# First unit in columns of 128, chunk 0 weights in a row, second block's x asked for later

**Trace summary.** One profiled execution on the slowest core, in us unless ns is written; L12 is line 12 of the kernel. 1 busy time (PEld: TensorE's weight loads), 2 busy tenths in 40 slices (PEclk: granted clock), 3 DMA queues, 4 the chain that ended last, 5 costly groups with the idle time before them and its releaser, 6 DMA issues.

```text
span 524.2 us, 8115 instructions; the slowest of 8 cores (521.4 to 524.2 us)
## 1 busy us (share of the span) xinstructions
PE 513.5 (98%) x2584; PEld 244.4 (47%) x2584; DVE 269.3 (51%) x366; ACT 185.2 (35%) x289; POOL 193.0 (37%) x293
## 2 busy tenths in 40 slices
PE   7999899999999999999999999999999999999997
PEld 7644464444444444444444444444444444444443
DVE  4436644554436554684365767678644743641023
ACT  3521421322124613323513424263624624721311
POOL 3932222344331222231212343373255435435431
PEclk9999999999999999999999999999999999999999
DMA  7999425447874674553327469778336036112012
GB/s 199 139 189 207 93 61 102 121 67 128 175 154 100 171 162 144 129 167 75 105 97 198 65 118 190 134 145 179 60 130 187 6 122 165 37 80 82 0 59 103
DMA packets 46697, 63.45 MB, mean 121 GB/s; under 512 B 27968, under 2 KB 28224, under 8 KB 46656
## 3 DMA queue, kind: packets, MB, share of 16 engines
q1 hardware_dynamic: 36000, 44.05, 28.5%
q0 software_dynamic: 10368, 18.88, 24.8%
q10 hardware_dynamic: 288, 0.01, 0.0%
HBM read 60.83 MB, written 14.68 MB: 144 GB/s over the span
## 4 chain that ended last, share of the span: by engine, by line
PE 87%; DMA 8%; POOL 3%; DVE 1%; issue 1%; ACT 0%; SPq 0%; DVEq 0%; POOLq 0%; ACTq 0%
PE pp L234 45%; PE pp L290 21%; PE pp L266 11%; PE pp L280 11%; DMA wA<-w_attn 6%; POOL wA L594 2%; DMA xin<-x 1%; DVE xhatT L350 1%; POOL rstd L587 0%; PE pp L214 0%; DVE rs L456 0%; POOL nmr L589 0%; DVE bst L341 0%; DVE x L458 0%; ACT aa L507 0%
## 5 line engine op out<-in xcount | busy, mean ns | idle before, releaser
L234 PE MATMUL pp<-xhatT,wA 128*128 128x512 bf16 (+1 forms) x1328 | 278.9, 371 | 3.4 <-DMA wA<-w_attn 2.0
L234 PEld LDWEIGHTS pp<-xhatT,wA 128*128 128x128 bf16 x1328 | 129.2, 98 | 150.9 <-issue 6.2
L634 POOL TENSOR_TENSOR y<-kk,sg 128x512 bf16<-128x512 f32 x32 | 42.8, 1338 | 103.4 <-DVE kk L384 103.4
L290 PE MATMUL pp<-wF_v,ksq 128*128 128x512 bf16 (+1 forms) x264 | 58.0, 373 | 0.0
L290 PE MATMUL pp<-wF_r,xr 128*128 128x512 bf16 x256 | 58.0, 379 | 0.0
L280 PE MATMUL pp<-xk,wF_k 128*128 128x512 bf16 x256 | 55.9, 379 | 0.0
L266 PE MATMUL pp<-wo,y 128*128 128x512 bf16 x256 | 55.9, 379 | 0.0
L415 DVE TENSOR_TENSOR rs<-pp,rs 128x512 f32<-128x512 f32 x30 | 20.5, 690 | 68.7 <-PE pp L290 68.7
L364 DVE TENSOR_TENSOR kk<-pp,kk 128x512 f32<-128x512 f32 x32 | 22.1, 689 | 56.3 <-PE pp L234 30.1
L664 POOL TENSOR_TENSOR xf<-xf,rs 128x512 f32<-128x512 f32 x24 | 31.4, 1310 | 51.2 <-DVE rs L415 51.2
L513 ACT ACTIVATE sg<-pp 128x512 f32<-128x512 f32 x32 | 19.1, 598 | 85.3 <-PE pp L234 85.3
(11 more groups left out here) (40 smaller groups left out, 350.3 us busy)
## 6 DMA issues: line engine op xcount, KB each, us to landing
wA<-w_attn POOLq DMA_DIRECT2D x40, 256.0 KB, 7.1
xin<-x SPq DMA_DIRECT2D x16, 512.0 KB, 6.0
x<-x SPq DMA_DIRECT2D x16, 512.0 KB, 5.4
out<-x SPq DMA_DIRECT2D x15, 512.0 KB, 3.0
xf<-out SPq DMA_DIRECT2D x12, 512.0 KB, 5.0
out<-xf SPq DMA_DIRECT2D x12, 512.0 KB, 3.3
wo<-w_out POOLq DMA_DIRECT2D x8, 256.0 KB, 6.8
wF_k<-w_ffn POOLq DMA_DIRECT2D x8, 256.0 KB, 6.8
```

What stands on the lines that cost most here:

```text
L234: ins = pe.matmul(bank(name, b, c)[:, lo:hi], wA[:, c, m, kc * 128:(kc + 1) * 128], xhatT[:, b % 2, kc, lo:hi], start=(kc == 0), stop=(kc ...
L290: ins = pe.matmul(bank(name, b, i)[:, :hi - lo], src[:, kc, t * 128:(t + 1) * 128], w[:, kc * D + lo: kc * D + hi], start=(kc == 0), stop= ...
L634: po.tensor_tensor(y2[:, y2_slot(b, c), :], kk[:, u % 2, :], sg[:, u % 2, :], OP.mult).then_inc(y2_done, 1)
```

**Old kernel.**

| what | value |
|---|---|
| time, median of 3 | 529.0 us |
| the profiled execution: time, span | 525.76 us, 524.2 us |
| spans of the 8 cores | 521.4 to 524.2 us |
| PE, DVE, ACT, POOL busy | 98%, 51%, 35%, 37% of the span |
| granted TensorE clock | 1.00 from 0 to 160 us in every stretch read |
| PE busy, 60 to 80 us; 80 to 160 us | 19.20 of 20 us; 80 of 80 us |
| mean busy share of the 16 DMA engines, 20 to 50 us | 1.06 to 1.07 (overlapping packets count twice) |
| PE's first product of x and weights; its unbroken run | starts at 15.52; from 20.40 us |
| PE waits for weights, up to 130 us | 2.0 us in 3 waits, at 49.72, 55.35 and 58.46 us |

**Task.**

```python
def _layernorm(x): m, v = mean(x), var(x); return (x - m) / sqrt(v + 1e-5)

# attention-like layer, 1024 wide, per sequence of 2048 tokens
h = _layernorm(x)
h = h * rsqrt(sum(h * h) + EPS) * gamma * D ** 0.5      # rmsnorm
q, k, v, a, g = h @ wq, h @ wk, h @ wv, sigmoid(h @ wa), h @ wg
y[t] = a[t] * y[t - 1] + k[t] * v[t]                    # scan over tokens
x = x + (q * y * silu(g)) @ wo
# ffn layer
h = _layernorm(x); hp = h shifted by one token
xr, xk = mu_r * h + (1 - mu_r) * hp, mu_k * h + (1 - mu_k) * hp
x = x + sigmoid(xr @ W_r) * (relu(xk @ W_k) ** 2 @ W_v)
```

**Patch.** The first unit is made in columns of 128 and 256 as the tiles of block 0 come; tile 0 takes its gamma on ScalarE and the others on VectorE, where before each tile was halved between the two. GpSimd issues all five pieces of chunk 0 in a row after the first root. The x tiles of block 1 are asked for when pieces (3,2), (3,4), (4,1), (4,2) have landed instead of (1,4), (2,2), (3,0), (3,3). Their statistics and roots move later in the units (0,2) to (0,4), and unit (1,0) makes all five matrices for tokens 0 to 255 before those for 256 to 511.

```diff
--- before.py
+++ after.py
@@ -23,10 +23,10 @@
         + [(b, c) for c in range(FIRST, NCH) for b in range(2)])
 
 
-NORM = {1: {(0, 2): (0, 1), (0, 3): (2,)},
+NORM = {1: {(0, 3): (0, 1)},
         2: {(1, 2): (0,), (1, 3): (1,), (1, 4): (2,), (0, 5): (3,)},
         3: {(2, 1): (0,), (2, 2): (1,), (2, 3): (2, 3)}}
-APPLY = {1: {(0, 3): (0, 1), (0, 4): (3,)},
+APPLY = {1: {(0, 3): (0, 1), (0, 4): (2, 3)},
          2: {(1, 3): (0,), (1, 4): (1,), (1, 7): (2, 3)},
          3: NORM[3]}
 
@@ -43,15 +43,14 @@
 
 
 
-
-GROUPS = [(_n, 0, _t) for _t in range(NT) for _n in "tu"]
+GROUPS = [("t", 0, _t) for _t in range(NT)]
 for _b, _c in UNITS:
     for _m in MATS:
         GROUPS.append((_m, _b, _c))
         if (_m, _b, _c) == ("a", 0, FIRST - 1):
             GROUPS += [("t", 1, 0), ("t", 1, 1)]
-        if (_m, _b, _c) in (("k", 1, 0), ("v", 1, 0)):
-            GROUPS.append(("t", 1, 2 if _m == "k" else 3))
+        if (_m, _b, _c) in (("q", 1, 0), ("g", 1, 0)):
+            GROUPS.append(("t", 1, 2 if _m == "q" else 3))
     if (_b, _c) in OUT_AT:
         GROUPS += [("o", OUT_AT[_b, _c], i) for i in range(8)]
 for _b in range(NB):
@@ -204,18 +203,16 @@
         def idle_products(n):
 
             for _ in range(n):
-                pe.matmul(bank("u", 0, 3)[:, :128], ident[:, :], ident[:, :], start=True, stop=True)
+                pe.matmul(bank("q", 0, 0)[:, :128], ident[:, :], ident[:, :], start=True, stop=True)
 
         def turn(b, t):
             take("t", b, t)
             pe.wait_ge(applied[1], NT * b + t + 1)
             for kc in range(NCH):
-                name = "u" if b == 0 and kc >= 4 else "t"
                 ins = pe.transpose(
-                    bank(name, b, t)[:, :].bitcast(BF16)[:, kc * 128:(kc + 1) * 128],
+                    bank("t", b, t)[:, :].bitcast(BF16)[:, kc * 128:(kc + 1) * 128],
                     xn[:, t % 2, kc * 128:(kc + 1) * 128], ident[:, :])
-                if kc == NCH - 1 or b == 0 and kc == 3:
-                    ins.then_inc(full_of(name, b, t), 1)
+            ins.then_inc(full_of("t", b, t), 1)
 
         def columns(b, c, m, lo, hi):
             name = MATS[m]
@@ -237,16 +232,32 @@
             if hi == L:
                 ins.then_inc(full_of(name, b, c), 1)
 
-        def first_unit(b):
-
-            for m in range(3):
-                columns(b, 0, m, 0, 256)
-                if m < 2:
-                    turn(b, m + 2)
-            for m in range(3):
-                columns(b, 0, m, 256, L)
-            for m in range(3, 5):
-                columns(b, 0, m, 0, L)
+        def first_unit():
+
+            idle_products(45)
+            columns(0, 0, 0, 0, 128)
+            turn(0, 1)
+            columns(0, 0, 1, 0, 128)
+            turn(0, 2)
+            columns(0, 0, 0, 128, 256)
+            columns(0, 0, 1, 128, 256)
+            turn(0, 3)
+            columns(0, 0, 2, 0, 256)
+            for t in (2, 3):
+                for m in range(3):
+                    columns(0, 0, m, t * 128, (t + 1) * 128)
+            columns(0, 0, 3, 0, L)
+            columns(0, 0, 4, 0, L)
+
+        def joining_unit():
+
+            for m in range(4):
+                columns(1, 0, m, 0, 256)
+            turn(1, 2)
+            columns(1, 0, 4, 0, 256)
+            turn(1, 3)
+            for m in range(5):
+                columns(1, 0, m, 256, L)
 
         def project(b, c):
             for m in range(5):
@@ -313,12 +324,11 @@
         pe.wait_ge(ident_p, 2)
         idle_products(85)
         turn(0, 0)
-        idle_products(45)
-        turn(0, 1)
-        idle_products(30)
         for b, c in UNITS:
-            if c == 0 and b < 2:
-                first_unit(b)
+            if (b, c) == (0, 0):
+                first_unit()
+            elif (b, c) == (1, 0):
+                joining_unit()
             else:
                 project(b, c)
             if (b, c) in OUT_AT:
@@ -343,14 +353,13 @@
             ve.bn_aggr(mv[w][:, t, :], bst[w][:, t, :]).then_inc(agg[w], 1)
 
         def turned_tile(b, t):
-            if (b, t) == (0, 0):
+            if (b, t) == (0, 1):
                 ve.wait_ge(gam_in, 16)
             wait_full(ve, "t", b, t)
-            k = 4 if b == 0 else NCH
             ve.tensor_tensor(
-                xhatT[:, b, :k, t * 128:(t + 1) * 128],
-                bank("t", b, t)[:, :].bitcast(BF16)[:, :k * 128].rearrange("p (k n) -> p k n", n=128),
-                gam[:, :k].unsqueeze(2).to_broadcast([128, k, 128]), OP.mult
+                xhatT[:, b, :, t * 128:(t + 1) * 128],
+                bank("t", b, t)[:, :].bitcast(BF16).rearrange("p (k n) -> p k n", n=128),
+                gam[:, :].unsqueeze(2).to_broadcast([128, NCH, 128]), OP.mult
             ).then_inc(free_of("t", b, t), 1)
 
         def unit(b, c):
@@ -362,8 +371,6 @@
             wait_full(ve, "v", b, c)
             wait_free(ve, "k", b, c)
             ve.tensor_tensor(kk[:, s, :], bank("v", b, c)[:, :], kk[:, s, :], OP.mult).then_inc(free_of("v", b, c), 1)
-            if (b, c) == (0, FIRST - 1):
-                statistics(1, 1, 3, xin)
             wait_free(ve, "v", b, c)
             wait_free(ve, "a", b, c)
             if u >= 2:
@@ -376,9 +383,12 @@
             if (b, c) == (0, FIRST - 1):
                 turned_tile(1, 0)
                 turned_tile(1, 1)
+                statistics(1, 1, 2, xin)
             wait_full(ve, "q", b, c)
             ve.wait_ge(scanned, u + 1)
             ve.tensor_tensor(kk[:, s, :], ss[:, s, :], bank("q", b, c)[:, :], OP.mult).then_inc(free_of("q", b, c), 1)
+            if (b, c) == (0, FIRST - 1):
+                statistics(1, 1, 3, xin)
             ve.wait_ge(sg_done, u + 1)
             wait_free(ve, "q", b, c)
             ve.tensor_tensor(kk[:, s, :], kk[:, s, :], bank("g", b, c)[:, :], OP.mult).then_inc(free_of("g", b, c), 1)
@@ -415,11 +425,8 @@
             ve.tensor_tensor(rs[:, i % 4, :], bank("w", b, i)[:, :], rs[:, i % 4, :], OP.mult).then_inc(free_of("w", b, i), 1)
 
         ve.memset(xh2T[:, :, PAD - 1:PAD], 0.0).then_inc(ready_v, 1)
-        statistics(1, 0, 0, xin)
-        statistics(1, 0, 1, xin)
-        turned_tile(0, 0)
-        statistics(1, 0, 2, xin)
-        statistics(1, 0, 3, xin)
+        for t in range(NT):
+            statistics(1, 0, t, xin)
         for t in range(1, NT):
             turned_tile(0, t)
         ve.wait_ge(mu_in, 16)
@@ -465,7 +472,7 @@
             ac.wait_ge(rooted[w], n + 1)
             if w == 1 and n >= 2:
                 if n < 2 * NT + 2:
-                    wait_full(ac, "u" if n < NT + 2 else "t", (n - 2) // NT, (n - 2) % NT)
+                    wait_full(ac, "t", (n - 2) // NT, (n - 2) % NT)
                 else:
                     ac.wait_ge(turned[1][n % 2], 16 * (n // 2 - NT))
             if w == 2 and n >= 2:
@@ -474,16 +481,15 @@
                 dst[:, n % 2, :], src[:, t, :], AF.Identity, bias=nmr[w][:, t:t + 1],
                 scale=rstd[w][:, t:t + 1]).then_inc(applied[w], 1)
 
-        def turned_tile(t):
-            if t == 0:
-                ac.wait_ge(gam_in, 16)
-            wait_full(ac, "u", 0, t)
-            for kc in range(4, NCH):
+        def first_tile():
+
+            ac.wait_ge(gam_in, 16)
+            wait_full(ac, "t", 0, 0)
+            for kc in range(NCH):
                 ins = ac.activation(
-                    xhatT[:, 0, kc, t * 128:(t + 1) * 128],
-                    bank("u", 0, t)[:, :].bitcast(BF16)[:, kc * 128:(kc + 1) * 128], AF.Copy,
-                    scale=gam[:, kc:kc + 1])
-            ins.then_inc(free_of("u", 0, t), 1)
+                    xhatT[:, 0, kc, :128], bank("t", 0, 0)[:, :].bitcast(BF16)[:, kc * 128:(kc + 1) * 128],
+                    AF.Copy, scale=gam[:, kc:kc + 1])
+            ins.then_inc(free_of("t", 0, 0), 1)
 
         def times_gamma(b):
             for s in range(2):
@@ -505,8 +511,6 @@
             if u >= 2:
                 ac.wait_ge(scanned, u - 1)
             ac.activation(aa[:, u % 2, :], bank("a", b, c)[:, :], AF.Sigmoid).then_inc(free_of("a", b, c), 1)
-            if (b, c) == (0, FIRST - 1):
-                apply(1, 1, 2, xin, xn)
             wait_full(ac, "g", b, c)
             if u >= 2:
                 ac.wait_ge(y2_done, u - 1)
@@ -530,13 +534,9 @@
         ac.dma_start(mu[:, :], mu_d[:, :]).then_inc(mu_in, 16)
         ac.preload_act_table_set("sigmoid_and_others")
         apply(1, 0, 0, xin, xn)
-        turned_tile(0)
-        apply(1, 0, 1, xin, xn)
-        turned_tile(1)
-        apply(1, 0, 2, xin, xn)
-        apply(1, 0, 3, xin, xn)
-        turned_tile(2)
-        turned_tile(3)
+        first_tile()
+        for t in range(1, NT):
+            apply(1, 0, t, xin, xn)
         j = 0
         for b, c in UNITS:
             key(b, c)
@@ -609,13 +609,10 @@
             channel_multiplier=-1).then_inc(ident_p, 1)
         po.wait_ge(ready_p, 1)
         root(1, 0, 0)
-        load_weights(0, 0)
-        load_weights(0, 1)
```

(14 more changed lines are left out.)

**Estimate beforehand.** TensorE bounds the kernel from 69.16 us, full DMA engines before; block 1's joining counts. Scan at 58.8 plus 12.6 and 4.3 us ends unit (1,0) 0.6 us later, forecast as no change, 529.3 us, range 527.4 to 531.0.

**Effect.** The kernel now needs 1.3% more time.

The changed kernel takes 535.81 us (median of 4 runs, 535.42 to 535.95) where the kernel before takes 529.17 us on the same chip (median of 4, 528.7 to 530.02): ratio 1.0128, 95% interval 1.0115 to 1.0140, so 1.3% slower. The profiled execution took 535.93 us with a span of 534.0 us. The experiments ran on two other chips: the first four on one, where the kernel before takes 526.01 us, the last two on another, where it takes 525.92 us. So they are compared by their ratios, each to the kernel before on its own chip. Their expectations were written in microseconds of the first chip, with 529.2 us for the kernel before. The profile before the change took 525.76 us, less than every timed run of that kernel on the first chip (528.7 us and up) and as much as on the other two. A difference between the two profiles (9.8 us of span) is therefore some 3 us larger than the measured loss of 6.6 us.

What follows compares the result with a forecast made beforehand.

Steps and rivals of the forecast that it cites:

- The late asks: Loads for block 1: asking for x later lets weight piece (4,2) land 2 to 3 us sooner.
- The chain behind the scan: Unit (0,4)'s scan to unit (1,0)'s second half: VectorE's work, root, apply, transpose and gamma take 12.6 us.
- The smaller work behind it: Second half of unit (1,0): five half matrices left, 4.3 us, against three halves and two whole ones, 6.0 us.
- I estimate the scan of unit (0,4) at 58 to 60 us: VectorE's scan, after tiles 0 and 1 of block 1 and ScalarE's k copy; it was at 61.26.
- the prediction's own sum: Joining of block 1: scan at 58.8, 12.6 us to 71.4, then 4.3; unit (1,0) ends at 75.7 against 75.1.
- The first unit gains some 3 us: Start of block 0: tile 0 no longer waits for tile 1, and later tiles come 2 us sooner.
- The weights for chunk 4 can't land 3 us sooner, and TensorE would only wait for them: Weight loads before block 1 joins: full DMA engines, 25 pieces and 8 tiles at 57 us, limit the first unit's gain.
- Strongest way to slower: Block 1's x tile 1 lands 2 us later under weights sharing the engines, delaying the same chain: 531 us.

Runs made afterwards that it cites:

- the first four: Kernel before with only block 1's joining changed, 1.0114; changed kernel with block 1 put back, 1.0007, with x asked for early, 1.0133, with 114 idle products, 1.0090.
- the last two: Changed kernel with early asks and block 1's statistics, roots and applies at old places, ratio 1.0019; the changed kernel again, 532.58 us, ratio 1.0121.

**Why the prediction was wrong.**

It forecast no change, 529.3 us, in a range up to 531.0; measured were 535.81 us. The main cause of the measured loss is the new place of block 1's statistics, roots and applies: with x asked for early in both, the new placement took 1.0133 of the time before, the old one 1.0019. The late asks for x and the new first unit are not the cause: with the asks put back alone the ratio was still 1.0133, and the new first unit alone measured 1.0007.

In the changed kernel 21.07 us pass on every core from ScalarE's sigmoid of g of unit (0,3), here called the gate, to the second half of unit (1,0), TensorE's columns 256 to 511. On the slowest core before it was 15.54 us. With the old placement and only TensorE's new order in unit (1,0) it was 17.23 us, and that order leaves 1.7 us less work behind it, so it pays for itself; the other 3.8 us are the placement's.

- **The chain behind the scan was right.** The prediction summed 12.6 us from the start of the scan of unit (0,4) to the second half of unit (1,0): two gammas, statistics of tile 2, q product, statistics of tile 3, root, apply, transpose, gamma. The trace has 12.24 us on core 0 (66.76 to 79.00) and 12.23 on core 5 (61.16 to 73.39). The smaller work behind it (4.3 for 6.0 us) also holds: from the second half to the end it is 455.0 us before and 453.3 on core 5 after.

- **The step that failed: "I estimate the scan of unit (0,4) at 58 to 60 us".** It came at 61.16 us on core 5, the core with the shortest span, and at 66.76 on core 0, the slowest. The placement adds a chain ahead of the scan as well: behind the gate two statistics, two roots, two applies, then k's copy and the product, 8.8 us from the gate to the scan on both cores, where it was 7.6 on the slowest core before and 6.7 with the old placement. The prediction named these links but didn't add them up: a scan at 58.8 supposes the gate at 50.0 us, or only 6.5 us behind the gate of core 5. That gate moved only from 53.62 to 52.32 us, and on core 0 from 52.52 to 57.93, later than before: core 0 had lost 4.6 us of clock up to there, and its first x tile was measured 1.8 us later than before (6.26 for 4.49). With the scan at 61.16 the prediction's own sum gives a loss of 3.0 us, where core 5 lost 2.5.

- **The clock was left out.** The sum took TensorE at the 1.00 that every row before the change showed. The change makes gaps: in the profile core 0 was busy 1.05 of 4 us from 14 to 18 us and 1.86 of 4 from 62 to 66 us, and each time the clock then stood at 0.50. Before, TensorE's longest wait from 20 us on was 1.2 us on the slowest core and no fall followed. The cores don't all fall, but the metric is the slowest one. How it adds: the fall near 66 to 69 us is hidden behind VectorE's chain, as the chain is 21.07 us with and without it; the one behind the second half's start costs its full 1.7 us; one in the first unit is partly hidden (of the four cores whose first x tile came late in a second profile of the changed kernel, the one without a fall had its gate at 53.3 us and the three with one at 53.4, 54.1 and 54.8). With 114 idle products in the gaps, which leave the waits, the ratio was 1.0090 instead of 1.0121, on two chips that differ by 0.02% in the kernel before. So about a quarter of the loss is clock, 1.6 us, and three quarters, 0.9% or some 4.9 us, are the waits and what the idle products may add. The Trainium skill says in "TensorE: Matmul & The Clock Gate", section "What's actually happening", that 1.2 GHz is the default state of the array and that activity releases it. The trace agrees that each fall is to 0.50 and follows a thin stretch; not every thin stretch brought a fall, since core 5 of the changed kernel was busy 1.05 of 2 us from 56 us on and 0.81 of the next 2 and stayed at 1.00.

- **"The first unit gains some 3 us"** held on half of the cores at most. With only the first unit changed, TensorE's unbroken run began at 17.3 to 18.2 us on four cores, against 19.6 to 20.4 on the four earliest before, and at 20.2 to 22.0 us on the four whose x tile 0 was measured 1.4 to 2.6 us later, against 20.6 to 21.6 on the later four before. These late cores ended at 523.3 to 524.8 us, the others at 520.7 to 521.4. The late ones set the time.

- **"The weights for chunk 4 can't land 3 us sooner, and TensorE would only wait for them" was half right.** The early gain was indeed lost, but not to weights at unit (0,4): the changed kernel waits there for `xn`, 1.27 and 0.87 us on core 5, and for no weight. Where the x tiles were asked for early again, the waits for weights came back (0.60 us at 49.87) and the end did not move. The late asks did what the prediction says of them, and it was worth nothing, because x had landed when VectorE came to it.

- **Strongest way to slower.** It was put on x tile 1 of block 1 landing late. That didn't happen: the statistics of tiles 0 and 1 run back to back (59.30 and 60.81 on core 0) straight behind VectorE's own product, with no wait for a load. The direction named there was right, the cause was not.

On another chip, which has the speed of the profile before, the parts add up. The changed kernel took 532.58 us there and the kernel before 525.92. On its slowest core the gate came 1.1 us later than on the slowest core before, the chain is 5.5 us longer, and the 1.7 us of work saved behind it are lost again to the half clock: 6.6 us of span, 6.66 measured.

What stays open: a stretch at a clock of 0.81, which the changed kernel's profile on the first chip shows on all cores, and what it cost. It took 2.9 us of clock from cores 0 to 3 and 1.2 from cores 4 to 7, much of it ahead of the chain; but the ratio there (1.0128) and on the chip without it (1.0121) can't be told apart. Both kernels take 3.2 us longer on the first chip (529.17 for 525.92, 535.81 for 532.58), and the profile before took only 525.76. So the kernel before may have had such a stretch in its timed runs there too; no trace shows it.

**What to carry to other kernels.**

An engine that works strictly in program order turns a moved statement into a wait for others: when preparation of the next block is moved later to free a queue, look at what on the same engine now stands in front of the hand-off that another engine waits for, and write down the whole chain from the last event that the change doesn't move, not from its middle. Compute a new schedule's clock too: where TensorE's gaps grow, price a fall to half clock on the slowest core. A gain that only the fast cores have doesn't move a metric that is the slowest core.

**What the runs showed of the hardware that was not expected.**

The granted clock is not only 1.00 and 0.50. On the first chip, all eight cores of the changed kernel stood at 0.81 for a while from about 27 to 33 us on, cores 0 to 3 for some 15 us and cores 4 to 7 for some 6, with TensorE fully busy. The weight loads of core 0 then come every 0.26 us (33.02, 33.28, 33.54 us), where at full clock, from 50 us on, 14 take 2.90 us, 0.21 each. No other profile showed it: not that of the kernel before, and on the other two chips neither the changed kernel's nor those of the four others with its first unit.

The Trainium skill describes such a level in "TensorE: Matmul & The Clock Gate", section "Seeing it yourself": a peak-current limit takes a whole die to 13/16 of its clock after a third core begins dense products. The 0.81 and its equal length within each half of the cores agree. The page also says that it holds as long as the load lasts; here it ended after 6 to 15 us and full clock came back with TensorE as busy as before, and the profiles of six kernels on the two other chips don't have it, with TensorE 97 to 98% busy on their slowest cores, so that part is not borne out by these runs. What started it here was not found.

Cores of one execution differ in whether they fall to half clock. In the kernel before with only the treatment of block 1 changed, four of eight cores fell to half clock later than 48 us. From 48 to 84 us two of these four were idle 5.6 us, and so were the four that didn't fall, 5.6 to 5.7. So it isn't the sum of the idle time that decides, and a single core's profile doesn't tell what the slowest core will do.

In all eight profiles one core of each two neighbours (0 and 1, 2 and 3, 4 and 5, 6 and 7) begins to measure its first x tile at 4.4 to 4.8 us and the other at 5.9 to 7.1 us. Which of the two is late changes from one profile to the next. Why the loads come in this way was not tested. With the new first unit and the old treatment of block 1 the spans of the two neighbours differ by 1.7 us or more in every one of ten executions, so the lateness seems to last to the end. A change to the first microseconds has to be read on the late cores.
